# Expert products moved from phase 5 to phase 4, and the base product of the second tile moved into the output loop

## The chip, the cores and the metric

One Trainium2 chip, all 8 cores, one batch element per core, the same program on each. The metric is the device time of the slowest core in microseconds (us). A profile shows one execution on its slowest core. Below, PE is TensorE, DVE is VectorE, ACT is ScalarE, POOL is GpSimd and SP is SyncE.

## The reference

Per core x is 2048 x 1024. A layer of attention with random features is followed by a layer norm, then a feed-forward part that picks one of 8 experts per batch element, and a second layer norm:

```python
q, k, v = split_heads(x @ Wq.T + bq), split_heads(x @ Wk.T + bk), split_heads(x @ Wv.T + bv)
alpha = softmax(k @ W0 - 0.5 * sum(k * k), over all tokens and features)
N, D = einsum('bhlf,bhld->bhfd', alpha, v), alpha.sum(axis=2)
phi = softmax(q @ W0, axis=-1)
ctx = (phi @ N) / (phi @ D + 1e-6)
x = layernorm(x + ctx @ Wo.T + bo)
...
m1, m2 = x.mean(axis=1), (x * x).mean(axis=1)
idx = argmin(losses(m1, m2, disc_mu, disc_sigma), over the 8 experts)
h = relu(x @ down_W[idx] + down_b[idx])
a = h @ up_W[idx] + up_b[idx]
y = x @ base_W.T + base_b + a @ conv_W[idx].T + conv_b[idx]
x = layernorm(x + y)
```

## The kernel before

The program is written out by hand: each engine has one list of instructions that runs in the order of the Python code, and semaphores order the engines against each other. All matrices live in SBUF as bfloat16; GpSimd's DMAs convert from float32 on the way. `wg` holds two weight matrices at a time: its first half (`wg[:, 0:8192]`) wk, then wq, then the expert weights in turn, then the base weights; its second half wv and then wo.

The stages are: k for all tokens (L279), v (L320), then phase 3 (q, its features and their transposes, L354 to L413). **Phase 4** loops over c = 0..7, a pair of heads each: features of k (`p4` matmuls L551 and L557, in four groups, each followed by an exponential on ScalarE, L566), then 16 pairs of matmuls that sum features times v (L581, L589), and a few small steps that normalise the sums of the pair before (`p4_zpair`, `p4_recip`, `p4_bc`, `p4_ndb_evac`). **Phase 5** is a pipeline over the 16 tiles of 128 tokens with steps s = 0..19: `p5_A(s)` (L644, and 16 small ScalarE activations), `p5_B` (transposes), `p5_C_mm(s - 2)` (the output projection, L716 to L722, 20 matmuls), layer norm of tile s - 3, `p5_CW(s - 2)` (ScalarE copies the two PSUM banks of the projection away), `p5_D(s - 4)` (transposes, and statistics for the choice of expert). The token tiles for the residual come by DMA into four slots (`xslot`), reloaded when the projection of a slot's tile is done.

The choice of the expert is known only when all tokens are through phase 5. So that it needn't be waited for, the product of up_W and conv_W, 65 x 1024 ("expert product" below, `emit_me(e)`), is made for all eight experts in advance. Each needs 2048 KB of conv_W in `wg[:, 0:8192]` and 130 KB of up_W in `scr`, and consists of two halves of eight matmuls (L459, L456), the second waiting for ScalarE's copy of the first (L463). The result goes to DRAM (`mall_scratch`). The buffer is single, and the DMA of the next expert is issued at the end of `emit_me`:

```python
        def emit_me(e):
            wait("tensor", "gc", wct_gd[e])
            wait("tensor", "gw", wu_gd[e])
...
            if e + 1 < E:
                sched_wct_dma(e + 1, me_pe[e])
```

`sched_wct_dma` waits on GpSimd for the last matmul of product e and issues `wg<-wct` (L436) and `scr<-wuaug` (L438). `emit_me_next()` places the next product at its point of the code; `sched_wct_dma(0, pe_q_done)` starts the first transfer at the end of phase 3. In the kernel before, products 0 and 1 stand behind the head pairs c = 3 and c = 7 of phase 4, and products 2 to 7 in the steps s = 2, 4, ..., 12 of phase 5 (the calls at 14 and 16 find none left). Behind phase 4, GpSimd's list has `axD<-downw` and the four first token tiles.

After phase 5 come the losses and the choice. The base product of tile 0 (L875, L878) goes to banks 0 and 1; then the loss matmuls (L885 to L891), the minimum and the mask on VectorE, its broadcast (L904, L907, L911, L912), the bias of the chosen expert (L918, L920) and its sum with base_b (`rowstg`, L926, L928), a row of ones for the hidden layer (L931), the base product of tile 1 (L941, L944, banks 2 and 3), eight identities scaled by the mask (`mid128`, L949), with which matmuls select down_W (L970) and the expert product (L986); the hidden layer h in four parts (L1019); and the **output loop** over 16 tiles in alternate pairs of banks (L1050 to L1063, then statistics, scale and store). The loop waits, for tile lt, until ScalarE has emptied the banks of tile lt - 2 (L1090).

Of the kernel before, what the change touches and what calls it, by code (L numbers as in the profile page):

```python
# [9 lines left out]
AF = mybir.ActivationFunctionType  # L10
# [6 lines left out]
C = 8  # L17
# [16 lines left out]
AXB_H = 8192  # L34
AXB_MSEL = 10240
AXB_WDSEL = 11264
AXB_ROW = 11776
# [5 lines left out]
def build_program(dbg=()):  # L43
# [34 lines left out]
    with ExitStack() as ctx:  # L78
# [6 lines left out]
        axA = sb("axA", [128, 16384])  # L85
        axB = sb("axB", [128, 16384])
# [56 lines left out]
        def wait(eng, key, v):  # L143
            if v and v > 0:
                SCHED.append(("wait", eng, key, v))
                em(eng, lambda e, s=SEM[key], v=v: e.wait_ge(s, v))
# [379 lines left out]
        for c in range(C):  # L526
# [64 lines left out]
            if c >= 1:  # L591
                p4_bc(c - 1)
                p4_ndb_evac(c - 1)
            if c in (3, 7):
                emit_me_next()
        p4_dcol(C - 1)
        p4_zpair(C - 1)
# [205 lines left out]
        for s in range(LT + 4):  # L803
            if s < LT:
                p5_A(s)
            if 1 <= s <= LT:
                p5_B_mm(s - 1)
                p5_B_evac(s - 1)
            if 2 <= s <= LT + 1:
                p5_C_mm(s - 2)  # L810
            if 3 <= s <= LT + 2:
                p5_C_ln(s - 3)
            if 2 <= s <= LT + 1:
                p5_CW(s - 2)
            if 4 <= s <= LT + 3:
                p5_D(s - 4)
            if s in (2, 4, 6, 8, 10, 12, 14, 16):
                emit_me_next()
        ve_x2t_done = cnt["ve"]
        sc_x2_done = cnt["sc"]  # L820
# [48 lines left out]
        for oh in range(2):  # L869
            bank = pb[oh]  # L870
# [11 lines left out]
        for c in range(C):  # L882
# [38 lines left out]
                                                  convb_s[:, 512:1024],  # L921
                                                  start=True, stop=True), "pe")

        rowstg = axB[0:1, AXB_ROW:AXB_ROW + 1024]
        wait("vector", "pe", pe_bc2)
        emi("vector", lambda v: v.tensor_add(rowstg[0:1, 0:512], pb[5][0:1, 0:512],  # L926
                                             rows3b[0:1, 2048:2560]))
        ve_br = emi("vector", lambda v: v.tensor_add(rowstg[0:1, 512:1024],  # L928
                                             pb[6][0:1, 0:512],
                                             rows3b[0:1, 2560:3072]), "ve")  # L930
        ve_hone = emi("vector", lambda v: v.memset(  # L931
            axB[64:65, AXB_H:AXB_H + 2048], 1.0), "ve")

        wait("tensor", "ve", ve_mask)
        for oh in range(2):
            bank = pb[2 + oh]
            for kc in range(C):
                lhs = axC[:, kc * 2048 + 128: kc * 2048 + 256]
                rhs = wg[:, kc * 1024 + oh * 512: kc * 1024 + oh * 512 + 512]
                emi("tensor", lambda t, o=bank[:, 0:512], a=lhs, b=rhs,  # L940
                    st=(kc == 0): t.matmul(o, a, b, start=st, stop=False))  # L941
            emi("tensor", lambda t, o=bank[:, 0:512], a=identb_s[:],
                b=axA[:, 1024 + oh * 512:1024 + oh * 512 + 512]:
                t.matmul(o, a, b, start=False, stop=False))  # L944

        wait("vector", "ve", ve_mbc)
        mid128 = scr
        for e in range(E):
# [10 lines left out]

        wait("tensor", "ga", gd_dw)  # L960
        wait("tensor", "ve", ve_mid)
        wait("tensor", "ve", ve_br)
        wait("tensor", "sc", sc_x2_done)
        for c in range(C):
            for e in range(E):
                dwe = axD[:, AXD_DW + c * 512 + e * 64:AXD_DW + c * 512 + e * 64 + 64]
                emi("tensor", lambda t, o=pb[6][:, c * 64:c * 64 + 64],
                    a=mid128[:, e * 128:e * 128 + 128], b=dwe,
                    st=(e == 0), sp=(e == E - 1):
                    t.matmul(o, a, b, start=st, stop=sp),  # L970
                    "pe" if (c == C - 1 and e == E - 1) else None)
# [4 lines left out]
        for oh in range(2):  # L976
# [11 lines left out]
            msel_pe[oh] = cnt["pe"]  # L988
        wait("scalar", "pe", pe_wd)
        sc_wd = emi("scalar", lambda sc: sc.activation(  # L990
            axB[:, AXB_WDSEL:AXB_WDSEL + 512], pb[6][:, 0:512],
            AF.Identity, bias=0.0, scale=1.0), "sc")
        wait("scalar", "pe", msel_pe[1])
        emi("scalar", lambda sc: sc.activation(
# [4 lines left out]
            AF.Identity, bias=0.0, scale=1.0), "sc")  # L999
        dbg_out("wdsel", axB[:, AXB_WDSEL:AXB_WDSEL + 512], [("sc", sc_wd)])  # L1000

        dbg_out("msel", axB[0:65, AXB_MSEL:AXB_MSEL + 1024], [("ve", ve_br)])

        wait("tensor", "sc", sc_wd)
# [3 lines left out]
        for ltb in range(4):  # L1008
            if ltb - 1 in h_sc:
                wait("tensor", "sc", h_sc[ltb - 1])  # L1010
            for kc in range(C):
                lhs = axB[:, AXB_WDSEL + kc * 64:AXB_WDSEL + kc * 64 + 64]
                rhs = axC[:, kc * 2048 + ltb * 512: kc * 2048 + ltb * 512 + 512]
                if kc == C - 1:
                    pe_h = emi("tensor", lambda t, o=pb[5][0:64, 0:512], a=lhs, b=rhs:
                               t.matmul(o, a, b, start=False, stop=True), "pe")
                else:
                    emi("tensor", lambda t, o=pb[5][0:64, 0:512], a=lhs, b=rhs,
                        st=(kc == 0): t.matmul(o, a, b, start=st, stop=False))  # L1019
            wait("scalar", "pe", pe_h)  # L1020
            h_sc[ltb] = emi("scalar", lambda sc, ltb=ltb: sc.activation(
                axB[0:64, AXB_H + ltb * 512:AXB_H + ltb * 512 + 512],
                pb[5][0:64, 0:512], AF.Relu, bias=bdcol[:], scale=1.0), "sc")
        sc_h_done = cnt["sc"]
        dbg_out("hbuf", axB[0:65, AXB_H:AXB_H + 2048], [("sc", sc_h_done)])

# [6 lines left out]
        for lt in range(LT):  # L1033
# [6 lines left out]
                wait("tensor", "sc", o_sc[lt - 2])  # L1040
            for oh in range(2):
                bank = b0 if oh == 0 else b1
                if lt > 1:
                    for kc in range(C):
                        lhs = axC[:, kc * 2048 + lt * 128:
                                  kc * 2048 + lt * 128 + 128]
                        rhs = wg[:, kc * 1024 + oh * 512:
                                 kc * 1024 + oh * 512 + 512]
                        emi("tensor", lambda t, o=bank[:, 0:512], a=lhs, b=rhs,
                            st=(kc == 0): t.matmul(o, a, b, start=st, stop=False))  # L1050
                emi("tensor", lambda t, o=bank[:, 0:512], a=onesrow_s[:],
                    b=rowstg[0:1, oh * 512:oh * 512 + 512]:
                    t.matmul(o, a, b, start=False, stop=False))  # L1053
                if lt > 1:
                    emi("tensor", lambda t, o=bank[:, 0:512], a=identb_s[:],
                        b=axA[:, lt * 1024 + oh * 512:lt * 1024 + oh * 512 + 512]:
                        t.matmul(o, a, b, start=False, stop=False))
                ffn_pe[(lt, oh)] = emi("tensor", lambda t, o=bank[:, 0:512],
                                       a=axB[0:65, AXB_H + lt * 128:
                                             AXB_H + lt * 128 + 128],  # L1060
                                       b=axB[0:65, AXB_MSEL + oh * 512:
                                             AXB_MSEL + oh * 512 + 512]:
                                       t.matmul(o, a, b, start=False, stop=True), "pe")  # L1063
# [167 lines left out]
```

How the kernel before makes its waits and increments, by code:

```python
        def wait(eng, key, v):  # L143
            if v and v > 0:
                SCHED.append(("wait", eng, key, v))
                em(eng, lambda e, s=SEM[key], v=v: e.wait_ge(s, v))
# [1 line left out]
        def emi(eng, build, inckey=None, n=1):  # L148
            if inckey is None:
                SCHED.append(("op", eng, None, 0))
                em(eng, build)
                return None
            cnt[inckey] += n
            SCHED.append(("op", eng, inckey, n))
            em(eng, lambda e, b=build, s=SEM[inckey], n=n: b(e).then_inc(s, n))
            return cnt[inckey]
```

## Time and profile before

| | us |
|---|---|
| median of two runs (629.76 and 637.2) | 633.48 |
| profiled execution, its time | 622.96 |
| profiled execution, its span on the slowest core (7) | 621.4 |
| spans of the eight cores | 608.0 to 621.4 |
| TensorE matmuls busy | 478.0 (77%) |
| ScalarE busy | 243.2 (39%) |
| VectorE busy | 215.6 (35%) |

A share of busy time is an average over stages that have different limits; the start of the kernel and its end are dense matmuls, the middle is not. The granted clock of TensorE is given as a share of 2.4 GHz, so that 0.50 is 1.2 GHz. On the slowest core phase 4 goes from about 237 to 303 us, phase 5 from there to about 500 us, the choice and the hidden layer to 532.6 us, and the output loop to the end.

### The profile page before, as it was taken

To read this page: it belongs to the slowest core of one execution; us is meant where nothing else is said; L and a number is where in the kernel's file an instruction comes from. 1 tells how busy PE (TensorE), PEld (TensorE's weight loads), DVE (VectorE), ACT (ScalarE), POOL (GpSimd) and SP (SyncE) were. 2 spreads that over 40 slices of the span, in tenths; PEclk is the share of its full clock that TensorE was granted. 3 is DMA by queue.
4 is the path that set the end of the run, shared out by engine and by line. 5 is a ranking of instruction groups with operands and counts; after the bars stand their busy time and mean duration, and the time that the engine had idled before them with its cause. 6 is when DMAs were issued, how large, how long until landed. Compare 5 with 4: busy or idle time off the path is not lost.

```text
span 621.4 us, 8812 instructions; the slowest of 8 cores (608.0 to 621.4 us)
## 1 busy us (share of the span) xinstructions
PE 478.0 (77%) x2919; PEld 239.0 (38%) x2919; DVE 215.6 (35%) x581; ACT 243.2 (39%) x760; POOL 26.7 (4%) x54
## 2 busy tenths in 40 slices
PE   0589999997787776777617796696688577699994
PEld 0234444444444436756402343343344234233331
DVE  3000024445666663233200432442435561233332
ACT  0123310004556664332521873664757501323333
POOL 2020000000000000000200111011000000000000
PEclk9989999999999997596857998998889979799997
DMA  7669442007000006152394865955919100112222
GB/s 99 114 106 161 92 83 52 1 1 136 1 2 1 2 2 127 19 101 53 61 165 79 170 110 107 175 87 111 169 25 190 28 1 1 68 68 103 102 101 102
DMA packets 10429, 49.28 MB, mean 79 GB/s; under 512 B 1917, under 2 KB 3072, under 8 KB 7889
## 3 DMA queue, kind: packets, MB, share of 16 engines
q0 software_dynamic: 6864, 38.12, 35.6%
q1 hardware_dynamic: 3522, 10.60, 4.7%
q8 instruction: 25, 0.41, 0.3%
q14 instruction: 18, 0.15, 0.1%
HBM read 77.38 MB, written 9.45 MB: 140 GB/s over the span
## 4 chain that ended last, share of the span: by engine, by line
PE 56%; DMA 22%; ACT 8%; DVE 7%; issue 5%; POOL 1%; ACTq 0%; DVEq 0%; POOLq 0%
DMA scr<-wuaug 13%; PE pb L1050 8%; PE pb L320 8%; PE pb L279 6%; PE pb L459 5%; PE pb L354 4%; DMA axA<-xT 4%; DMA xstg<-xtok 4%; PE pb L716 3%; ACT scr L390 2%; ACT scr L395 2%; PE pb L581 2%; PE pb L551 2%; PE pb L1053 2%; DMA wg<-wk 2%
## 5 line engine op out<-in xcount | busy, mean ns | idle before, releaser
L716 PE MATMUL pb<-wg,axD 128*128 128x512 bf16 x256 | 62.5, 388 | 23.5 <-DMA xstg<-xtok 16.3
L390 ACT ACTIVATE scr<-pb,mxb 128x64 bf16<-128x64 f32 x128 | 42.2, 330 | 94.7 <-DVE mxb L385 94.7
L279 PE MATMUL pb<-axA,wg 128*128 128x512 bf16 x224 | 56.6, 395 | 24.7 <-DMA axA<-xT 23.2
L1050 PE MATMUL pb<-wg,axC 128*128 128x512 bf16 x224 | 54.6, 387 | 3.1 <-ACT iostg L1090 3.1
L354 PE MATMUL pb<-axA,wg 128*128 128x512 bf16 x224 | 53.6, 379 | 1.1 <-DVE axC L327 1.1
L459 PE MATMUL pb<-wg,scr 128*65 128x512 bf16 x112 | 32.4, 438 | 28.0 <-DMA scr<-wuaug 21.1
L320 PE MATMUL pb<-wg,axA 128*128 128x512 bf16 x224 | 53.6, 379 | 0.0
L667 ACT ACTIVATE axD<-pb,ddbuf 128x64 bf16<-128x64 f32 x128 | 46.8, 385 | 6.3 <-DVE ddbuf L656 5.9
L673 ACT ACTIVATE axD<-pb,ddbuf 128x64 bf16<-128x64 f32 x128 | 47.4, 391 | 0.0
L284 ACT ACTIVATE axD<-pb,smallsb 128x512 bf16<-128x512 f32 x32 | 22.0, 687 | 60.2 <-PE pb L276 60.2
L716 PEld LDWEIGHTS pb<-wg,axD 128*128 128x128 bf16 x256 | 24.6, 99 | 50.9 <-issue 27.4
L279 PEld LDWEIGHTS pb<-axA,wg 128*128 128x128 bf16 x224 | 22.4, 101 | 53.4 <-issue 29.5
L395 ACT ACTIVATE scr<-pb,mxb 128x64 bf16<-128x64 f32 x128 | 42.8, 334 | 0.0
L358 DVE TENSOR_SCALAR scr<-pb,smallsb 128x512 bf16<-128x512 f32 x32 | 24.0, 751 | 30.5 <-PE pb L351 30.5
L656 DVE RECIPROCAL ddbuf<-pb 128x6 f32<-128x6 f32 (+1 forms) x48 | 7.2, 179 | 78.7 <-PE pb L644 78.6
L1050 PEld LDWEIGHTS pb<-wg,axC 128*128 128x128 bf16 x224 | 22.1, 99 | 30.9 <-issue 5.5
L327 DVE TENSOR_TENSOR axC<-pb,bvbc 128x512 bf16<-128x512 f32 x32 | 22.1, 692 | 32.6 <-PE pb L317 32.6
L551 PE MATMUL pb<-w0pb,axD 128*128 128x128 bf16 x128 | 24.3, 271 | 11.7 <-DVE scr L533 10.0
L566 ACT ACTIVATE scr<-pb 128x512 bf16<-128x512 f32 x32 | 19.1, 597 | 36.1 <-PE pb L554 36.0
L320 PEld LDWEIGHTS pb<-wg,axA 128*128 128x128 bf16 x224 | 21.8, 98 | 26.6 <-issue 0.4
L1065 DVE BATCH_NORM_STATS2 lnst<-pb 128x6 f32<-128x512 f32 x16 | 11.2, 699 | 58.9 <-PE pb L1063 58.9
L463 ACT CAST scr<-pb 65x512 bf16<-65x512 f32 x16 | 9.3, 582 | 52.9 <-PE pb L456 40.1
(177 smaller groups left out, 741.3 us busy)
## 6 DMA issues: line engine op xcount, KB each, us to landing
wg<-wct POOLq DMA_DIRECT2D x8, 2048.0 KB, 15.9
out<-iostg SPq DMA_DIRECT2D x16, 512.0 KB, 2.6
axA<-xT POOLq DMA_DIRECT2D x4, 1024.0 KB, 13.4
wg<-wk POOLq DMA_DIRECT2D x2, 1024.0 KB, 10.4
wg<-wv POOLq DMA_DIRECT2D x1, 2048.0 KB, 27.9
wg<-wq POOLq DMA_DIRECT2D x1, 2048.0 KB, 14.2
wg<-wo POOLq DMA_DIRECT2D x1, 2048.0 KB, 15.6
xstg<-xtok POOLq DMA_DIRECT2D x8, 256.0 KB, 11.4
```

The costliest lines, as they stand in the source:

```text
L279: st=(kc == 0): t.matmul(o, a, b, start=st, stop=False))
L320: st=(kc == 0): t.matmul(o, a, b, start=st, stop=False))
L354: st=(kc == 0): t.matmul(o, a, b, start=st, stop=False))
L358: v.tensor_scalar(o, a, b, None, ALU.add), "ve")
L390: sc.activation(o, i_, AF.Exp, bias=b, scale=1.0))
L395: sc.activation(o, i_, AF.Exp, bias=b, scale=1.0), "sc")
L459: st=(kc == 0): t.matmul(o, a, b, start=st, stop=False))
L551: t.matmul(o, a, b, start=True, stop=False))
L667: sc.activation(o, i_, AF.Identity, bias=0.0, scale=r))
L673: sc.activation(o, i_, AF.Identity, bias=0.0, scale=r), "sc")
L716: st=(kc == 0): t.matmul(o, a, b, start=st, stop=False))
L1050: st=(kc == 0): t.matmul(o, a, b, start=st, stop=False))
```

## The change

Three things move. In phase 4 a product is placed behind every head pair from c = 1 on: products 0 to 6. In phase 5 only one is left, product 7 at s = 2. And before the output loop, the base product of tile 1 is no longer made ahead; the loop makes it. The row sums and the row of ones move behind the scaled identities on VectorE, and two results go to PSUM bank 3, which is now free (down_W's selection from bank 6, the hidden layer from bank 5).

```diff
@@ -591,7 +591,7 @@
             if c >= 1:
                 p4_bc(c - 1)
                 p4_ndb_evac(c - 1)
-            if c in (3, 7):
+            if c >= 1:
                 emit_me_next()
@@ -814,7 +814,7 @@
                 p5_CW(s - 2)
             if 4 <= s <= LT + 3:
                 p5_D(s - 4)
-            if s in (2, 4, 6, 8, 10, 12, 14, 16):
+            if s == 2:
                 emit_me_next()
@@ -921,28 +921,6 @@
-        rowstg = axB[0:1, AXB_ROW:AXB_ROW + 1024]
-        wait("vector", "pe", pe_bc2)
-        emi("vector", lambda v: v.tensor_add(rowstg[0:1, 0:512], pb[5][0:1, 0:512],
-                                             rows3b[0:1, 2048:2560]))
-        ve_br = emi("vector", lambda v: v.tensor_add(rowstg[0:1, 512:1024],
-                                             pb[6][0:1, 0:512],
-                                             rows3b[0:1, 2560:3072]), "ve")
-        ve_hone = emi("vector", lambda v: v.memset(
-            axB[64:65, AXB_H:AXB_H + 2048], 1.0), "ve")
-
-        wait("tensor", "ve", ve_mask)
-        for oh in range(2):
-            bank = pb[2 + oh]
-            for kc in range(C):
-                lhs = axC[:, kc * 2048 + 128: kc * 2048 + 256]
-                rhs = wg[:, kc * 1024 + oh * 512: kc * 1024 + oh * 512 + 512]
-                emi("tensor", lambda t, o=bank[:, 0:512], a=lhs, b=rhs,
-                    st=(kc == 0): t.matmul(o, a, b, start=st, stop=False))
-            emi("tensor", lambda t, o=bank[:, 0:512], a=identb_s[:],
-                b=axA[:, 1024 + oh * 512:1024 + oh * 512 + 512]:
-                t.matmul(o, a, b, start=False, stop=False))
-
         wait("vector", "ve", ve_mbc)
         mid128 = scr
@@ -959,12 +937,11 @@
         wait("tensor", "ve", ve_mid)
-        wait("tensor", "ve", ve_br)
         wait("tensor", "sc", sc_x2_done)
...
-                emi("tensor", lambda t, o=pb[6][:, c * 64:c * 64 + 64],
+                emi("tensor", lambda t, o=pb[3][:, c * 64:c * 64 + 64],
@@ -999,6 +976,15 @@
+        rowstg = axB[0:1, AXB_ROW:AXB_ROW + 1024]
+        wait("vector", "pe", pe_bc2)
+        emi("vector", lambda v: v.tensor_add(rowstg[0:1, 0:512], pb[5][0:1, 0:512],
+                                             rows3b[0:1, 2048:2560]))
...
@@ -1040,7 +1026,7 @@
             for oh in range(2):
                 bank = b0 if oh == 0 else b1
-                if lt > 1:
+                if lt > 0:
                     for kc in range(C):
```

On TensorE, at the end of the head pair c = 1 in phase 4 (L581 and its kin sum features times v, L505 is `p4_bc`, L551 opens the next pair, L459 and L456 are an expert product):

```order
 L585 MATMUL pb<-onescol_s,scr 128x1
 L505 MATMUL pb<-invz,indic_s 128x1
+L459 MATMUL pb<-wg,scr 65x512 x7
+L456 MATMUL pb<-wg,scr 65x512
+L459 MATMUL pb<-wg,scr 65x512 x7
+L456 MATMUL pb<-wg,scr 65x512
 L551 MATMUL pb<-w0pb,axD 128x128
 L557 MATMUL pb<-negmask_s,scr 128x128
```

A product now stands between the two pairs; the same piece is added behind c = 2, 4, 5 and 6, and was already there behind 3 and 7.

On POOL, from the end of phase 4 into phase 5 (L605 is the load for down_W's selection, L619 the first four token tiles, L726 a reload of a slot):

```order
 L438 DMA scr<-wuaug 128x520
+L436 DMA wg<-wct 128x8192
+L438 DMA scr<-wuaug 128x520
...
 L605 DMA axD<-downw 128x4096
 L619 DMA xstg<-xtok 128x1024 x2
 L619 DMA scr<-xtok 128x1024 x2
-L726 DMA xstg<-xtok 128x1024
-L436 DMA wg<-wct 128x8192
-L438 DMA scr<-wuaug 128x520
```

Five more pairs of expert transfers are issued ahead of `downw` and the first token tiles, one is left to wait in front of them as before, and none stands between the reloads of phase 5.

On DVE, between the broadcast of the mask and the output loop (L911 and L912 copy the mask; L949, now L927, is the eight scaled identities; L926, L928 and L931, now L981, L983 and L986, the rows):

```order
 L911 COPY maskbc<-pb 128x8
 L912 CAST mask<-pb 8x1
-L926 TENSOR_TENSOR axB<-pb,rows3b 1x512
-L928 TENSOR_TENSOR axB<-pb,rows3b 1x512
-L931 MEMSET axB 1x2048
-L949 TENSOR_SCALAR scr<-identb_s,maskbc 128x128 x8
...
+L927 TENSOR_SCALAR scr<-identb_s,maskbc 128x128 x8
+L932 TENSOR_TENSOR mtmp<-smallsb,maskbc 64x8
+L935 TENSOR_REDUCE bdcol<-mtmp 64x1
+L981 TENSOR_TENSOR axB<-pb,rows3b 1x512
+L983 TENSOR_TENSOR axB<-pb,rows3b 1x512
+L986 MEMSET axB 1x2048
```

The identities come first and the rows last.

## Rows read from the trace of the kernel before

**Rows 1.** Waits, whole span: engine, what waited, for what; us, times, longest.
```profile
PE pb L459 <- DMA scr<-wuaug: 21.1, 5, 4.6
...
PE pb L716 <- DMA xstg<-xtok: 16.3, 1, 16.3
```

**Rows 2.** Chain in order of time, phase 5: start, us, what.
```profile
362.88 16.10 DMA scr<-wuaug
379.23 3.17 PE pb L459 x7
...
386.56 16.08 DMA scr<-wuaug
```

**Rows 3.** GpSimd's timeline, issues of transfers 0 and 2: start, us, line.
```profile
236.76 0.54 POOL L438 DMA_DIRECT2D scr<-wuaug  x1
...
303.75 0.54 POOL L438 DMA_DIRECT2D scr<-wuaug  x1
```

**Rows 4.** DMA issues with us to landing: transfers 0 and 1; core 6's eight.
```profile
scr<-wuaug POOLq DMA_DIRECT2D x1, 130.0 KB, 15.2
...
scr<-wuaug POOLq DMA_DIRECT2D x1, 130.0 KB, 15.9
...
DMA to landing us min/median/max: 12.6/14.1/15.6
```

**Rows 5.** Windows of phase 4: stretch, us, busy by engine, granted clock, DMA share, GB/s.
```profile
256.00:264.10 8.10, 6.03 (x69) 5.44 (x69) 2.79 (x10) 2.39 (x4) 0.00 (x0) 0.56 0.01 2
...
269.00:275.00 6.00, 3.87 (x68) 3.36 (x66) 1.99 (x8) 2.66 (x5) 1.05 (x2) 1.00 0.73 110
```

**Rows 6.** TensorE's timeline: product 1 on core 7; a product on core 4.
```profile
298.02 1.70 PE L459 MATMUL pb<-wg,scr 128*65 128x512 bf16 x7
...
383.80 3.17 PE L459 MATMUL pb<-wg,scr 128*65 128x512 bf16 x7 [0.87 <-ACT scr L463]
```

**Rows 7.** TensorE's timeline, first and second projection of phase 5.
```profile
329.56 3.57 PE L716 MATMUL pb<-wg,axD 128*128 128x512 bf16 x8 [16.26 <-DMA xstg<-xtok]
...
342.13 1.89 PE L716 MATMUL pb<-wg,axD 128*128 128x512 bf16 x8
```

**Rows 8.** TensorE's timeline, projections of tiles 2, 12, 13 and 15.
```profile
348.94 1.89 PE L716 MATMUL pb<-wg,axD 128*128 128x512 bf16 x8 [0.99 <-ACT iostg L736]
...
464.31 1.89 PE L716 MATMUL pb<-wg,axD 128*128 128x512 bf16 x8 [0.81 <-ACT iostg L736]
...
471.67 1.89 PE L716 MATMUL pb<-wg,axD 128*128 128x512 bf16 x8 [1.11 <-ACT iostg L736]
...
484.96 1.89 PE L716 MATMUL pb<-wg,axD 128*128 128x512 bf16 x8 [0.88 <-ACT iostg L736]
```

**Rows 9.** Timeline between phase 5 and the output loop, VectorE and TensorE.
```profile
506.60 0.20 PE L885 MATMUL pb<-discw,mcols 128*1 128x8 f32 x2
...
509.25 0.14 DVE L912 CAST mask<-pb 8x1 bf16<-8x1 f32 x1
...
512.10 1.76 DVE L931 MEMSET axB<- 1x2048 bf16 x1 [0.48 <-issue]
...
513.90 1.39 DVE L949 TENSOR_SCALAR scr<-identb_s,maskbc 128x128 bf16<-128x128 bf16 x8
...
515.65 2.03 PE L970 MATMUL pb<-axD,scr 128*128 128x64 bf16 x64 [1.42 <-DVE bdcol L957]
...
532.62 0.37 PE L1053 MATMUL pb<-axB,onesrow_s 1*128 1x512 bf16 x1 [1.20 <-ACT axB L1021]
```

**Rows 10.** TensorE's timeline, start of the second and third tile of the loop.
```profile
533.88 0.39 PE L1053 MATMUL pb<-axB,onesrow_s 1*128 1x512 bf16 x1
...
538.29 3.57 PE L1050 MATMUL pb<-wg,axC 128*128 128x512 bf16 x8 [3.07 <-ACT iostg L1090]
```

**Rows 11.** Chain in order of time, the next two half tiles.
```profile
543.22 1.73 PE pb L1050 x8
545.80 1.73 PE pb L1050 x8
```

More of the change, by code:

```diff
@@ L990, in build_program @@
         sc_wd = emi("scalar", lambda sc: sc.activation(
-            axB[:, AXB_WDSEL:AXB_WDSEL + 512], pb[6][:, 0:512],
+            axB[:, AXB_WDSEL:AXB_WDSEL + 512], pb[3][:, 0:512],
             AF.Identity, bias=0.0, scale=1.0), "sc")
@@ L1000, in build_program @@
         dbg_out("wdsel", axB[:, AXB_WDSEL:AXB_WDSEL + 512], [("sc", sc_wd)])
+        rowstg = axB[0:1, AXB_ROW:AXB_ROW + 1024]
+        wait("vector", "pe", pe_bc2)
+        emi("vector", lambda v: v.tensor_add(rowstg[0:1, 0:512], pb[5][0:1, 0:512],
+                                             rows3b[0:1, 2048:2560]))
+        ve_br = emi("vector", lambda v: v.tensor_add(rowstg[0:1, 512:1024],
+                                             pb[6][0:1, 0:512],
+                                             rows3b[0:1, 2560:3072]), "ve")
+        ve_hone = emi("vector", lambda v: v.memset(
+            axB[64:65, AXB_H:AXB_H + 2048], 1.0), "ve")
         dbg_out("msel", axB[0:65, AXB_MSEL:AXB_MSEL + 1024], [("ve", ve_br)])
@@ L1014, in build_program @@
                 if kc == C - 1:
-                    pe_h = emi("tensor", lambda t, o=pb[5][0:64, 0:512], a=lhs, b=rhs:
+                    pe_h = emi("tensor", lambda t, o=pb[3][0:64, 0:512], a=lhs, b=rhs:
                                t.matmul(o, a, b, start=False, stop=True), "pe")
                 else:
-                    emi("tensor", lambda t, o=pb[5][0:64, 0:512], a=lhs, b=rhs,
+                    emi("tensor", lambda t, o=pb[3][0:64, 0:512], a=lhs, b=rhs,
                         st=(kc == 0): t.matmul(o, a, b, start=st, stop=False))
@@ L1022, in build_program @@
                 axB[0:64, AXB_H + ltb * 512:AXB_H + ltb * 512 + 512],
-                pb[5][0:64, 0:512], AF.Relu, bias=bdcol[:], scale=1.0), "sc")
+                pb[3][0:64, 0:512], AF.Relu, bias=bdcol[:], scale=1.0), "sc")
         sc_h_done = cnt["sc"]
@@ L1053, in build_program @@
                     t.matmul(o, a, b, start=False, stop=False))
-                if lt > 1:
+                if lt > 0:
                     emi("tensor", lambda t, o=bank[:, 0:512], a=identb_s[:],
```

## The prediction

> **What bounds the kernel now.** I read the table of waits first. TensorE's DMA waits in the middle of the kernel are five waits for `scr<-wuaug`, 21.1 us in total, and one of 16.3 us for `xstg<-xtok` [rows 1]. The first belongs to the expert products and the second stands behind one of their transfers in GpSimd's queue, so I followed the chain of waits in time there [rows 2]: a transfer of 16.10 us lands, one expert product (two halves of eight matmuls) runs, the next transfer is issued, and so on. `wg[:, 0:8192]` is a single buffer and `sched_wct_dma(e + 1)` waits for the last matmul of product e, so the loop is strictly serial whatever lies between. From issue to issue it takes 386.56 - 362.88 = 23.68 us, made of 16.10 us landing, 0.25 us to the first matmul and 7.33 us for the product and the next issue [rows 2]. Eight of these must happen. What a placement can choose is only which other work stands between two products. In phase 5 of the kernel before that is two whole steps, which leave TensorE waiting 21.1 / 5 = 4.2 us of the 23.7; the rest of the kernel (projections at the start, the base and output loop at the end) is TensorE back to back and is not touched, except at its entry.
>
> **Edit 1: a product after every head pair in phase 4.** The order shows seven products there where there were two. The queue of GpSimd issued transfer 0 at 236.76 and transfer 2, the first one that belongs to phase 5, at 303.75 [rows 3]: 67.0 us for eight head pairs and two products. A product at full clock ("warm" below, "cold" at half) costs 303.75 - 298.02 = 5.73 us [rows 3, 6], so eight pairs alone are 67.0 - 2 x 5.73 = 55.5 us, or 6.9 us each; the windows show one of 8.1 us at granted clock 0.56 and one of 6.0 us at 1.00 [rows 5]. Between two products there would now be one pair, 6 to 8 us, under a transfer of about 15 us. The transfers in phase 4 itself, with no token loads beside them, landed after 15.2 and 15.9 us on this core [rows 4]. They weren't waited for, since three or four pairs lay between. After the change they are: TensorE finishes the pair and then stands still for about 8 us each time, and neither VectorE nor ScalarE has anything later to do, since the tokens' phase begins only behind the last pair.
>
> One period becomes 15.6 us landing (between the 15.2 and 15.9 of [rows 4]) + 0.25 us + a product. The product costs 5.73 us at full clock; 7.33 us where TensorE came from a wait and ran its first eight at half clock (3.17 us for seven matmuls) [rows 2]; and some 1.5 us more, 8.8 us, where both halves are at half clock, as core 4 has it (3.17 us for the second seven too) [rows 6]. The wait before it grows from 4.2 to about 8 us, so I take 7.5 us. Period 15.6 + 0.25 + 7.5 = 23.35 us. Transfer 7 takes the place of transfer 2 as the last issue before phase 5: 236.76 + 7 x 23.35 = 400.2 instead of 303.75, **+96.5 us**. The bounds are 12.6 us landing with the warm product (18.6 us a period, +63.3 us), and 16.1 us with the cold one (25.15 us, +109.0 us) [rows 2, 4, 6].
>
> **Edit 2: phase 5 keeps one product, at step 2.** At the entry nothing changes. Behind transfer 7 the same GpSimd queue has the same `downw` and four token loads that stood behind transfer 2. The first output projection began at 329.56, 25.8 us after the issue [rows 3, 7], and it will again, because all of these have still to be moved. The product at step 2 stays too; the second projection began at 342.13 [rows 7]. From there on five products and their waits go. Before, the second to the sixteenth projection took 484.96 - 342.13 = 142.8 us [rows 7, 8]. Steps without a product are seen at two places: 348.94 - 342.13 = 6.81 us [rows 7, 8] and 471.67 - 464.31 = 7.36 us, where TensorE waited 1.11 us for ScalarE's copy of the projection [rows 8]. ScalarE is then late next: it must normalise one tile before it empties the banks of the next. I take 7.1 us for the twelve steps that have attention work, and 484.96 - 471.67 = 13.3 us for the last two: 98.5 us. **-44.3 us**, with bounds -47.8 (6.81) and -41.2 (7.36). The reloads of token tiles have four steps, 28 us, to land. The base weights and the reload of all products are issued at the same distance from the phase's end as before or earlier.
>
> The asymmetry is the point: phase 5 has 14 us of other work for a 16 us transfer and phase 4 has 7 us, so a product costs phase 4 23.35 - 6.9 = 16.4 us, where leaving phase 5 saves 44.3 / 5 = 8.9 us.
>
> **Edit 3: the entry to the last loop.** VectorE had its copy of the mask at 509.25, then the two row additions, a memset of 1.76 us and only then the eight masked identities (1.39 us from 513.90), and TensorE began `axD,scr` at 515.65 [rows 9]. Now the identities come first: 509.4 + 1.4 + 0.4 = 511.2, -4.4 us. The row work moves behind them, and TensorE's weight selection and hidden layer, 17 us until 532.6 [rows 9], cover its 3.2 us; nothing else is queued behind it on VectorE. The 18 matmuls of the second tile, which had filled TensorE's wait, go into the loop. There TensorE was idle for 3.07 us before the third tile at 538.29 [rows 10], and came back at half clock: 543.22 - 538.29 = 4.9 us for a half tile, against 545.80 - 543.22 = 2.6 us for the next [rows 10, 11]. The second tile starts at 533.88 and takes two halves of 2.6 us, to 539.1, so the third starts 0.8 us later but at full clock, 2.3 us shorter: -1.5 us. Against that, with the 18 matmuls gone, TensorE has only small work from 506.6 [rows 9] to 511.2. The loop shows that such a pause can cost the clock [rows 10]; if it falls here, the 64 selection matmuls and part of the next 16 run at half rate. I take +2.7 us, from 0 to +5.5. Sum **-3.2 us**, bounds -5.9 and +2.5 (the clock stays low and the loop gains nothing).
>
> **A price from the skill.** The shortest transfer of the weights lands after 12.6 us, those in phase 4 after 15.2 and 15.9 us [rows 4]. The Trainium skill, "DMA: Bandwidth & Descriptors", section "Anatomy of one DMA — SWDGE (gpsimd) path", fits such a transfer by 2.0 us plus bytes over 436e3 per us; as an estimate that is 6.8 us for 2048 KB. By that price the pair would hide the transfer and the change would gain. This case's trace doesn't agree, and the sum goes by the trace.
>
> **Sum.** +96.5 - 44.3 - 3.2 = +49.0 us. The profiled execution has a span of 621.4 us and a time of 622.96 us; the two other runs gave 629.76 and 637.2 us. The profiled one is the fastest of three, so I add to the mean of the three, 630.0 us: **679 us**.
>
> **Rivals.**
> 1. *The transfers hide under the pairs after all* (the other side). One mechanism: a transfer that lands in under 6.9 us. Then phase 4 is 55.5 + 7 x 5.73 = 95.6 us, +28.6 us, and the total is +28.6 - 44.3 - 3.2 = -18.9 us: **611 us**. It begins to win where 7 periods equal 67.0 + 47.5 us, a period of 16.3 us, a landing of 8.6 us. For it speaks only that no token load competes in phase 4; against it, the two transfers there had none and took over 15 us, and the shortest seen is 12.6 us [rows 4]. Chance 0.03.
> 2. *Fast landings and a warm clock.* All at 12.6 us and 5.73 us: +63.3 - 47.5: **646 us**. Core 6's median is 14.1 us [rows 4], but the slowest core sets the time. Chance 0.06.
> 3. *Cold clock in phase 4 and landings as in phase 5*: +109.0 - 44.3 - 0: **695 us**. For it: the phase falls to clock 0.56 even now with pairs in a row [rows 5]. Chance 0.13.
> 4. *Phase 5 gives back less*, because ScalarE never gets the pauses in which it caught up: 8.5 us a step would take 16.8 us off the gain: **696 us**. Against it, steps in a row measured 7.36 us at most [rows 8]. Chance 0.05.
>
> **Chances and range.** The forecast has 0.73; these four have 0.27. From 660 (14.1 us landing and a product of 6.3 us, a period of 20.65 us and +77.6 us) to 697 us holds the forecast, rival 4 and nearly all of rival 3: some 0.85. A measurement of this kernel tells about 2%, 13 us, from no change. Only rival 1 is below that: faster 0.03, within 2% 0.02 (a landing near 9 us), slower 0.95.
>
> **What would show it.** In the profile after, phase 4 should be about 163 us long instead of 67, with seven waits for `scr<-wuaug` of 5 to 10 us each and a period of 22 to 25 us; the page's TensorE row should drop to half in eight or ten of its slices. Phase 5's steps should be 6.8 to 7.4 us, bounded by ScalarE. `axD,scr` should start some 11 us after the base tile instead of 15.7, with its 64 matmuls at 2 us (warm) or nearer 4 (cold), and the loop should show no pause before the third tile. The prediction falls if the landing in phase 4 is far from 15.6 us, or if a phase 5 step is above 8 us.

## The result and the profile after

| | before | changed |
|---|---|---|
| median, us | 628.57 (10 runs, 623.0 to 637.2) | 677.15 (11 runs, 671.5 to 681.99) |
| profiled execution, us | 622.96 | 671.7 |
| spans of the cores, us | 608.0 to 621.4 | 653.5 to 670.1 |

The ratio is 1.078, with a 95% interval of 1.074 to 1.082: the changed kernel is slower by 48 us. The prediction was 679 us, in a range of 660 to 697. Some executions of every kernel here are slower by some per cent, at a lower granted clock on one die; the medians are over all runs and the ratios over the others alone, so the two can differ by about 1%.

Here are the first lines of the page of the changed kernel: totals, then TensorE's busy share and granted clock in 40 slices.

```profile
span 670.1 us, 8810 instructions; the slowest of 8 cores (653.5 to 670.1 us)
...
PE 485.8 (72%) x2919; PEld 236.5 (35%) x2919; DVE 213.8 (32%) x581; ACT 242.7 (36%) x760; POOL 26.7 (4%) x54
...
PE   0779999987788765336533542699888758799995
...
PEclk9979999999999977577567865699999966999998
```

TensorE does the same 2919 matmuls. From the 15th slice on its row is at 2 to 6 tenths for twelve slices, with the clock at 5 to 8 tenths: that is the longer phase 4, with a transfer waited for before each product, and phase 5's entry.

The waits show the same from the other side. The columns are those of [rows 1].

```profile
PE pb L459 <- DMA scr<-wuaug: 72.4, 7, 12.8
...
PE pb L716 <- DMA xstg<-xtok: 14.3, 1, 14.3
PE pb L716 <- ACT iostg L736: 12.3, 14, 1.8
```

Five waits of 21.1 us became seven of 72.4 us. The wait for the first token tile is about what it was (16.3 us), as the same queue stands before it. In the steps of phase 5 the wait that is left is the one for ScalarE, 0.9 us a step.

The chain of waits in phase 4, in order of time, answers to [rows 2]:

```profile
286.86 14.57 DMA scr<-wuaug
301.71 3.17 PE pb L459 x7
...
306.17 3.17 PE pb L459 x7
...
310.83 14.18 DMA scr<-wuaug
325.25 3.17 PE pb L459 x7
...
329.71 3.17 PE pb L459 x7
...
334.37 13.32 DMA scr<-wuaug
```

Each period is a transfer, then a product of two halves, then the next issue. Both halves take 3.17 us for seven matmuls, which is half clock; in [rows 2] only the first did. The period from 310.83 to 334.37 is 23.54 us, as it was in phase 5 before. What stands under the transfer is now one head pair, as TensorE's timeline of this period shows:

```profile
313.92 0.38 PE L505 MATMUL pb<-invz,indic_s 2*128 2x1 f32 x2
325.25 3.17 PE L459 MATMUL pb<-wg,scr 128*65 128x512 bf16 x7 [10.95 <-DMA scr<-wuaug]
```

The pair ended at 314.3, and TensorE stood still for 10.95 us. From the end of the product before it at 309.8 this pair took 4.5 us, and the other pairs that follow a product took 4.3 to 4.4 us. In the kernel before, pairs in a row waited for VectorE's squares for the next pair (L533), and these waits are gone, as VectorE makes the squares while the product runs or is waited for. First the row of before, then of the changed kernel:

```profile
PE pb L551 <- DVE scr L533: 10.0, 6, 1.8
```

```profile
PE pb L551 <- DVE scr L533: 1.0, 1, 1.0
```

So a pair covers less of the transfer than the 6.9 us of the prediction. The period doesn't change by it, since the landing sets when the product starts. GpSimd's timeline bounds the phase, and answers to [rows 3]:

```profile
238.82 0.54 POOL L438 DMA_DIRECT2D scr<-wuaug  x1
...
399.79 0.54 POOL L438 DMA_DIRECT2D scr<-wuaug  x1
```

Seven periods make 399.79 - 238.82 = 161.0 us, 23.0 us each. The two traces, cut at the same points of the program, give the whole account (us, slowest core of each):

| stretch | before | changed | difference | forecast |
|---|---|---|---|---|
| start to the issue of transfer 0 | 236.8 | 238.8 | +2.1 | 0 |
| to the last issue ahead of phase 5 | 67.0 | 161.0 | +94.0 | +96.5 |
| to the second projection | 38.4 | 36.7 | -1.7 | 0 |
| to the sixteenth projection | 142.8 | 98.0 | -44.8 | -44.3 |
| to the base product of tile 0 | 15.0 | 15.0 | 0.0 | 0 |
| to the second half of the third tile | 43.3 | 42.8 | -0.5 | -3.2 |
| to the end | 78.2 | 77.8 | -0.3 | 0 |
| span | 621.4 | 670.1 | +48.7 | +49.0 |

The points after the second row are these starts in TensorE's timeline of the changed kernel, which answer to [rows 7, 8], and for the second half of the third tile a start in the chain of waits, which answers to [rows 11]:

```profile
436.46 1.89 PE L716 MATMUL pb<-wg,axD 128*128 128x512 bf16 x8
...
443.27 1.89 PE L716 MATMUL pb<-wg,axD 128*128 128x512 bf16 x8 [0.99 <-ACT iostg L736]
...
534.49 1.89 PE L716 MATMUL pb<-wg,axD 128*128 128x512 bf16 x8 [1.27 <-ACT iostg L736]
...
549.47 3.21 PE L875 MATMUL pb<-wg,axC 128*128 128x512 bf16 x8 [2.33 <-DVE mstat L799]
...
560.30 3.57 PE L947 MATMUL pb<-axD,scr 128*128 128x64 bf16 x64 [0.65 <-DVE mtmp L932]
563.68 7.02 PE L963 MATMUL pb<-axB,scr 65*65 65x512 bf16 x16
...
589.52 1.89 PE L1036 MATMUL pb<-wg,axC 128*128 128x512 bf16 x8
```

```profile
592.26 1.73 PE pb L1036 x8
```

The first step without a product takes 443.27 - 436.46 = 6.81 us, and the waits for ScalarE stand at the rows' ends. The last four rows of the timeline are the entry to the loop. The selection matmuls begin 549.47 to 560.30, 10.8 us after the base tile, where they began 15.7 us after it, but they take 3.57 us instead of 2.03 [rows 9], and the sixteen behind them 7.02 us: all at half clock. The third tile starts at 589.52 without a pause and at full clock.

### The profile page after: what moved, and what is told of

Same layout as the page of the kernel before. It is cut to its first block, busy times and chain, and to the rows that moved or that the text cites. A ratio compares the mean times of both kernels' runs of the same rounds, so it can differ in the third digit from the quotient of the medians.

```text
span 670.1 us, 8810 instructions; the slowest of 8 cores (653.5 to 670.1 us)
## 1 busy us (share of the span) xinstructions
PE 485.8 (72%) x2919; PEld 236.5 (35%) x2919; DVE 213.8 (32%) x581; ACT 242.7 (36%) x760; POOL 26.7 (4%) x54
## 4 chain that ended last, share of the span: by engine, by line
PE 54%; DMA 24%; ACT 10%; DVE 5%; issue 5%; POOL 1%; ACTq 0%; DVEq 0%; POOLq 0%
DMA scr<-wuaug 15%; PE pb L1036 8%; PE pb L320 7%; PE pb L716 7%; PE pb L459 6%; PE pb L279 6%; DMA axA<-xT 4%; PE pb L354 4%; DMA xstg<-xtok 3%; ACT scr L390 2%; ACT scr L395 2%; PE pb L1039 2%; PE pb L1043 1%; DMA wg<-wk 1%; PE pb L413 1%
## 5 line engine op out<-in xcount | busy, mean ns | idle before, releaser
L459 PE MATMUL pb<-wg,scr 128*65 128x512 bf16 x112 | 42.9, 547 | 79.6 <-DMA scr<-wuaug 72.4
L279 PE MATMUL pb<-axA,wg 128*128 128x512 bf16 x224 | 58.7, 406 | 24.5 <-DMA axA<-xT 24.4
L1036 PE MATMUL pb<-wg,axC 128*128 128x512 bf16 x240 | 56.7, 379 | 0.0
L354 PE MATMUL pb<-axA,wg 128*128 128x512 bf16 x224 | 53.6, 379 | 1.1 <-DVE axC L327 1.1
L459 PEld LDWEIGHTS pb<-wg,scr 128*65 128x65 bf16 x112 | 15.4, 150 | 102.1 <-issue 99.1
L395 ACT ACTIVATE scr<-pb,mxb 128x64 bf16<-128x64 f32 x128 | 42.8, 334 | 0.0
L279 PEld LDWEIGHTS pb<-axA,wg 128*128 128x128 bf16 x224 | 22.9, 103 | 55.0 <-issue 32.1
L354 PEld LDWEIGHTS pb<-axA,wg 128*128 128x128 bf16 x224 | 20.4, 98 | 20.8 <-issue 1.5
## 6 DMA issues: line engine op xcount, KB each, us to landing
wg<-wct POOLq DMA_DIRECT2D x8, 2048.0 KB, 14.4
```

The costliest lines, as they stand in the source:

```text
L395: sc.activation(o, i_, AF.Exp, bias=b, scale=1.0), "sc")
```

## The experiments

The twelve kernels ran in three groups, on three chips, each beside the kernel before. Its medians there were 627.9, 628.5 and 634.7 us, so ratios are compared where there are any.

**The two halves of the change.** `entry_only` is the kernel before with edit 3, `place_only` the changed kernel without it:

```diff
-            if c >= 1:
+            if c in (3, 7):
                 emit_me_next()
...
-            if s == 2:
+            if s in (2, 4, 6, 8, 10, 12, 14, 16):
                 emit_me_next()
```

That is `entry_only` against the changed kernel; `place_only` has the opposite lines against the kernel before.

> The kernel before with edit 3 alone (products placed as before). My theory, by what the changed kernel's trace shows at this place: the identities come about 4.5 us earlier, but the 64 selection matmuls and the 16 that follow run at half clock (+5 us), and the loop's pause goes; net -0.7 us, 628 us against 628.6, ratio 0.995 to 1.002. Rival (the prediction's own figure for the edit): the clock stays at full rate, -3 to -6 us, ratio 0.990 to 0.995.

> The changed kernel with edit 3 undone: only the products' places differ from before. My theory: the whole loss is here, +48 to +50 us, 677 to 679 us, ratio 1.075 to 1.080. Rival: part of the loss comes from the entry to the last loop; then under +44 us, ratio below 1.07.

`entry_only` gave 625.66 us, ratio 0.997 (0.993 to 1.001); `place_only` 676.4 us, ratio 1.080 (1.073 to 1.087). The loss is in the places of the products, whole. Edit 3 can't be told from nothing, nor the expected -0.7 us from a gain of 2 or 3 us. In `entry_only`'s trace the clock came back sooner than in the changed kernel's. These are TensorE's rows on its core 4:

```profile
509.20 2.99 PE L947 MATMUL pb<-axD,scr 128*128 128x64 bf16 x64 [0.91 <-DVE mtmp L932]
512.01 4.28 PE L963 MATMUL pb<-axB,scr 65*65 65x512 bf16 x16
```

The 80 matmuls took 7.1 us here, on all eight cores within 0.1, and 10.4 us on the slowest core of the changed kernel, against 5.5 in the kernel before. In the changed kernel they ranged from 7.1 us (cores 3 and 6) to 10.4 us. What the edit wins by an earlier start it loses in part, by a varying amount, to the clock.

**The identities alone.** `identities_first` is the kernel before with VectorE's order changed and the base product of tile 1 left where it was:

```diff
-        rowstg = axB[0:1, AXB_ROW:AXB_ROW + 1024]
-        wait("vector", "pe", pe_bc2)
...
         ve_bd = emi("vector", lambda v: v.tensor_reduce(
             bdcol[:], mtmp[0:64, 0:8], AX.X, ALU.add), "ve")
 
+        rowstg = axB[0:1, AXB_ROW:AXB_ROW + 1024]
+        wait("vector", "pe", pe_bc2)
```

> The kernel before with only the order on VectorE changed at the entry to the last loop: scaled identities first, then the row sums, then the row of ones; the base product of tile 1 stays where it was and fills TensorE's wait. Theory: the selection matmuls start right behind that base product, 14.3 us after the base tile of tile 0 began instead of 15.7, and at full clock (64 in 2.0 us): -1.3 us, more than edit 3 whole brings. Rival: the clock falls here too, 64 in 3.5 us, nothing gained.

Its time was 630.83 us, ratio 1.012 (1.000 to 1.024): no gain that the time of the whole program can show. TensorE's timeline shows the mechanism:

```profile
500.52 3.57 PE L875 MATMUL pb<-wg,axC 128*128 128x512 bf16 x8 [2.33 <-DVE mstat L799]
...
514.28 2.03 PE L970 MATMUL pb<-axD,scr 128*128 128x64 bf16 x64
516.15 3.62 PE L986 MATMUL pb<-axB,scr 65*65 65x512 bf16 x16
...
537.15 3.57 PE L1050 MATMUL pb<-wg,axC 128*128 128x512 bf16 x8 [2.20 <-ACT iostg L1090]
```

The selection starts 13.8 us after the base tile and runs at full clock, since the base product of tile 1 kept TensorE busy up to it. The third tile starts 36.6 us after the base tile, 38.35 before [rows 10]: 1.7 us in the trace, less than what the runs resolve. Why the measured ratio lies at or above 1 is open; nothing in this edit accounts for it.

**Is it the transfer?** `half_transfer` and `quarter_transfer` load half and a quarter of each expert's weights into the same buffer; all matmuls stay, and for the rest of their sum they read what lies in the buffer. They leave out part of the work and serve only to vary the size of the transfer.

```diff
-                wg[:, 0:8192], wct[:, e * 8192:(e + 1) * 8192]), "gc", 16)
+                wg[:, 0:4096], wct[:, e * 8192:e * 8192 + 4096]), "gc", 16)
```

> The changed kernel with half of each expert's 2048 KB loaded (4 of 8 column blocks; the other four blocks of the product use what lies in the buffer, so the expert product is wrong in half of its sum; all matmuls stay). Theory of the serial chain: a transfer lands after 7.5 to 8 us, just behind the head pair of 6 to 8 us, the period falls from 23.0 to about 14.5 us, 7 periods give back 60 us and the queue at phase 5's entry another 7: about 610 us, faster than the kernel before (ratio 0.96 to 0.98). Rival (the loss is TensorE's cold clock or the copies and waits within a product, not the transfer): the period stays above 20 us and the time above 650 us.

> The changed kernel with a quarter of each expert's weights loaded (512 KB; three quarters of each product's sum use what lies in the buffer, so the expert product is wrong). Half the bytes landed after 10 us instead of 14.4. If a landing is 5.7 us plus 4.3 us per 1024 KB, a quarter lands after 7.8 to 8 us; if it is proportional below some size, after 5 us. The period then is the head pair (5.5 to 8 us) or the landing, plus a product of 6 to 8 us: 14 to 15.5 us, and the time 605 to 618 us.

The half gave 625.26 us, ratio 1.000 (0.996 to 1.003), and the quarter 605.64 us in a single run. So the direction is the chain's: 1024 KB less a transfer take back the whole loss. But 610 us had been expected for the half, from a landing of 7.5 to 8 us. It was 8.3 to 8.9 us in the medians of seven cores and 10.0 on core 1, the slowest. The landings, by the rows of the DMA issues (KB, median us to landing), first of the half, then of the quarter:

```profile
wg<-wct POOLq DMA_DIRECT2D x8, 1024.0 KB, 10.0
```

```profile
wg<-wct POOLq DMA_DIRECT2D x8, 512.0 KB, 6.7
```

In the changed kernel 2048 KB took 14.4 us. Halving the bytes saved 4.4 us of 14.4, halving them again 3.3. The half kernel's period was (362.04 - 237.53) / 7 = 17.8 us by GpSimd's timeline, 5.2 us shorter than 23.0. That is 36.5 us over phase 4. Another 5.3 us came at phase 5's entry (31.4 us to the second projection instead of 36.7), as a smaller transfer stands ahead of the token tiles there. The kernel still waited 40.8 us in seven waits, as the landing of 10.1 us is longer than a pair. The half kernel's issues of transfers 0 and 7:

```profile
237.53 0.54 POOL L438 DMA_DIRECT2D scr<-wuaug  x1
...
362.04 0.54 POOL L438 DMA_DIRECT2D scr<-wuaug  x1
```

The quarter kernel's period was (346.43 - 237.60) / 7 = 15.5 us. Its landing of 6.9 us was still longer than a pair, by its row of waits:

```profile
PE pb L459 <- DMA scr<-wuaug: 21.1, 6, 4.9
```

The rival for this pair, that the period wouldn't follow the transfer, is refuted.

**Is it the clock?** Of the fourteen halves of products in phase 4, eleven ran at half clock, wholly or for the most part. Two kernels fill TensorE's wait with useless matmuls into a free bank, 20 and 48 behind each pair:

```diff
             if c >= 1:
+                for j in range(48):
+                    emi("tensor", lambda t: t.matmul(
+                        pb[4][:, 0:512], identb_s[:], axC[:, 0:512],
+                        start=True, stop=True))
                 emit_me_next()
```

> The changed kernel with 20 more matmuls of 128x512 into an unused bank behind each head pair from c = 1 on, in the time in which TensorE waits for the transfer. They do nothing but keep TensorE busy for 4.3 us at full clock or 8.5 us at half. Theory: the transfer sets when a product starts, so they cost nothing; the products, 8.3 us each on average in the changed kernel's trace, come nearer to the 5.7 us at full clock, and the whole time falls by 7 to 17 us, to 660 to 670 us. Rival 1 (the clock of the products is worth nothing, since only the transfer counts): 677 us, ratio unchanged. Rival 2 (the filler is late and delays the product): above 680 us.

> The changed kernel with 48 idle-time matmuls (128x512 into an unused bank) behind each head pair from c = 1 on, instead of the 20 of the run before, which ended 6.6 us before the transfer landed and left the products at half clock. 48 take 10.4 us at full clock and should end within 1 us of the landing. Theory (cold products are part of the period): most products run at full clock, 5.7 to 6.5 us instead of 8.3, and 7 periods lose 12 to 18 us: 660 to 665 us. Rival 1 (the clock falls all the same, or the filler is late by what it wins): 672 us or more, no gain. Rival 2 (transfer only): period unchanged with warm products, since the landing stretches.

With 20 the time was 673.65 us, ratio 1.078 (1.072 to 1.084): as the changed kernel, no gain. TensorE's timeline of `warm_filler` shows why this is no verdict on the clock:

```profile
311.43 4.49 PE L596 MATMUL pb<-axC,identb_s 128*128 128x512 bf16 x20
322.57 3.17 PE L459 MATMUL pb<-wg,scr 128*65 128x512 bf16 x7 [6.64 <-DMA scr<-wuaug]
```

The filler ran at full clock and ended at 315.9; 6.64 us later the product began cold all the same. I had placed it at the wrong end of the wait. With 48 the filler reached the landing:

```profile
342.78 10.53 PE L596 MATMUL pb<-axC,identb_s 128*128 128x512 bf16 x48
353.24 1.67 PE L459 MATMUL pb<-wg,scr 128*65 128x512 bf16 x7
...
356.00 1.67 PE L459 MATMUL pb<-wg,scr 128*65 128x512 bf16 x7 [0.87 <-ACT scr L463]
```

Four of the seven products of phase 4 ran wholly warm on this core. The time was 664.45 us, ratio 1.047 (1.039 to 1.055) against the changed kernel's 1.078: by the ratios 19 us back, by the medians 13 us, through added work. But on this core, the slowest of the profiled execution, phase 4 didn't get shorter, by GpSimd's timeline:

```profile
237.97 0.54 POOL L438 DMA_DIRECT2D scr<-wuaug  x1
...
398.63 0.54 POOL L438 DMA_DIRECT2D scr<-wuaug  x1
```

That is 160.7 us against 161.0. The products were faster, but the median landing of `scr<-wuaug` was 16.2 us here against 14.5 in the changed kernel, and the filler held up the first product by about 4 us. Over all eight cores the same stretch, from the issue of transfer 0 to that of transfer 7, was (us):

| core | 0 | 1 | 2 | 3 | 4 | 5 | 6 | 7 | mean |
|---|---|---|---|---|---|---|---|---|---|
| changed | 157.0 | 161.0 | 157.8 | 165.5 | 154.8 | 163.0 | 159.9 | 153.0 | 159.0 |
| filler_48 | 152.7 | 160.7 | 147.6 | 153.2 | 148.7 | 153.6 | 146.4 | 150.3 | 151.7 |

In `place_only`, with the products in the changed kernel's places and no filler, the mean was 160.6. So the cold clock was part of the loss: with the filler a period is 1.0 us shorter in the mean of the cores, 1.9 us on the core that gained most (core 6, all products warm), and nothing on core 1. The second rival, that the landing stretches, holds in full on core 1, where the median rose by 1.7 us; on the other cores it moved by -0.4 to +1.4 us and took only part of the gain. Why it stretches isn't shown, and the two kernels ran in different groups of runs. The landing sets when a product starts, and the clock how long it then takes before the next transfer may start: both are terms of the one period.

**Can the chain be broken?** With a single buffer, transfer and product exclude each other. The second half of `axA` is unused from the end of phase 3 until tile 8 of the first layer norm. `two_buffers` is the changed kernel with odd experts there, on semaphores of their own, and each product issuing the transfer of the next but one:

```diff
+        def wbuf(e):
+            return axA[:, 8192:16384] if e % 2 else wg[:, 0:8192]
...
-            if e + 1 < E:
-                sched_wct_dma(e + 1, me_pe[e])
+            if e + 2 < E:
+                sched_wct_dma(e + 2, me_pe[e])
...
         sched_wct_dma(0, pe_q_done)
+        sched_wct_dma(1, 0)
```

> The changed kernel with a second buffer for the expert weights: odd experts go to the second half of axA, free in phase 4, with semaphores of their own, and each product issues the transfer of the product after next. Places of the products as in the changed kernel. Theory (the loss is the serial chain transfer, product, transfer): transfers run behind each other, a period is the longer of one transfer, 14 to 15 us, and pair plus product, 12.6 us, so transfer 7 is no longer behind product 6 and phase 4 is 105 to 110 us long instead of 161; the first projection comes soon after: 605 to 625 us, ratio 0.96 to 0.995 to before. Rival (the loss is bandwidth, eight transfers in a short phase): phase 4 stays above 140 us and the time above 650 us.

It gave 616.27 us, ratio 0.979 (0.964 to 0.995). With the changed kernel's own places of the products it is 60 us faster than the changed kernel and some 2% faster than the kernel before. Phase 4, from the issue of transfer 0 (GpSimd's timeline) to the last step behind product 6 (TensorE's timeline), took 355.78 - 236.25 = 119.5 us, where the changed kernel took 399.26 - 238.82 = 160.4 us to the same step:

```profile
236.25 0.54 POOL L444 DMA_DIRECT2D scr<-wuaug  x1
```

```profile
355.78 0.35 PE L513 MATMUL pb<-invz,indic_s 2*128 2x1 f32 x2 [0.41 <-DVE invz L508]
```

That is longer than the 105 to 110 us expected, but far from the rival's 140. The part of the loss that came from taking turns is gone. Six waits for transfers, 32.3 us, remain: the transfers now queue behind one another, and their median landing, counted from the issue, is 19.4 us into `wg` and 20.6 us into `axA`.

**Places for two buffers.** `two_buffers_spread` puts products behind c = 1, 3, 4, 5, 7 and at s = 2, 4, 6. `two_buffers_early_tokens` adds the loads of the first two token tiles ahead of transfer 0, and moves down_W's load to the end of phase 5. `early_tokens_only` has these two moves of loads on the kernel before, with one buffer. `two_buffers_best` is `two_buffers_early_tokens` with c = 2, 4, 5, 6, 7.

```diff
+        for lt0 in range(2):
+            xsd[lt0] = emi("gpsimd", lambda g, lt=lt0: g.dma_start(
+                xstg[:, lt * 1024:lt * 1024 + 1024], xtok_t[lt]), XSEM[lt0], 16)
         sched_wct_dma(0, pe_q_done)
...
-            if c >= 1:
+            if c in (1, 3, 4, 5, 7):
                 emit_me_next()
```

> Two buffers, and the products where their transfers have landed: five in phase 4 behind c = 1, 3, 4, 5, 7 and three in phase 5 at s = 2, 4, 6. Theory: in phase 4 the transfers land every 15 us and the pairs and products take 12.6 to 20 us between them, so TensorE waits little; phase 4 about 85 to 90 us, phase 5 from the second projection on about 98.5 + 3 x 5.7 = 116 us instead of 142.8: total 605 to 615 us. Rival (the phase 5 steps with a product have waits of their own beside the transfer): 620 us or more.

> As two_buffers_spread, and the first two token tiles are loaded ahead of the expert transfers at the start of phase 4 (their slots are free then), while the load for down_W goes behind the last product. Theory: the first projection doesn't wait for its token tile (16 us of TensorE's wait in the kernel before), 8 to 14 us less than two_buffers_spread: 593 to 603 us. Rival (the wait only moves on to the next expert transfer, which stood behind in the same queue): within 3 us of two_buffers_spread.

> The kernel before with one edit: the first two token tiles are loaded at the start of phase 4, ahead of expert transfer 0, and down_W's load goes behind the last product. One buffer, products where they were. Theory: product 2 stood ready in its buffer from about 319 us and was held up by the first projection until 337, so the whole chain of phase 5 starts 12 to 17 us earlier: 612 to 617 us, ratio 0.97 to 0.98. Rival (the chain of transfers takes the wait over, and the end of phase 5 doesn't move): ratio above 0.99.

> The two-buffer kernel with early token tiles, products in phase 4 behind c = 2, 4, 5, 6, 7 instead of 1, 3, 4, 5, 7. Theory: its two waits for transfers, 16.2 us together (9.6 us the longest, at c = 1), mostly go, since two pairs more stand before the first product and transfer 1 fills the queue meanwhile: 580 to 586 us, ratio 0.92 to 0.935 to before. Rival (the wait moves to a later product, the eight transfers of 15 us being the bound of the phase): within 3 us of 592 us.

| kernel | median, us | ratio to before (95%) |
|---|---|---|
| two_buffers_spread | 608.45 | 0.974 (0.965 to 0.983) |
| two_buffers_early_tokens | 592.15 | 0.949 (0.939 to 0.959) |
| early_tokens_only | 617.65 | 0.971 (0.961 to 0.981) |
| two_buffers_best | 590.74 | 0.931 (0.925 to 0.937) |

`two_buffers_spread` came out as expected, but it isn't told apart from `two_buffers` by its ratio; its first projection waited 15.9 us for its token tile. `early_tokens_only` confirms that the first projection's wait stood in front of the chain: its TensorE timeline has the first projection at 312.96 and product 2 at 321.35, against 329.56 [rows 7] and 336.7 before.

```profile
312.96 3.19 PE L717 MATMUL pb<-wg,axD 128*128 128x512 bf16 x7 [0.35 <-issue]
...
321.35 1.67 PE L459 MATMUL pb<-wg,scr 128*65 128x512 bf16 x7 [2.01 <-DMA scr<-wuaug]
```

The edit alone is worth 3%, and with two buffers it took off 16 us, so the rival of a wait that only moves on is refuted. What the later load of down_W adds to that was not run by itself. `two_buffers_best` missed its 580 to 586 us, though its ratio is within the expected 0.92 to 0.935. Its median is 1.4 us below that of `two_buffers_early_tokens`, in another group of runs, and its trace has three waits for transfers where the other had two of 16.2 us:

```profile
PE pb L466 <- DMA scr<-wuaug: 13.6, 3, 8.1
```

Most of the wait stayed, as its rival said. By the ratios the two kernels differ by 2%, by the medians not at all, and they ran on two chips, on which the kernel before differed by 1%: whether the one is faster than the other is open. Both beat the kernel before by 5 to 7% and the changed kernel by about 85 us.

## Why the prediction was right

**The bound.** It was read from a chain in which each transfer began when the product before it ended. The placement experiments and the two buffers show that this exclusion is the cause: the loss went when the buffer doubled, with the products in the same places.

**Edit 1, +96.5 us forecast, +94.0 measured.** The form of the sum is right, but two of its terms were off in opposite directions, and that they nearly cancel is luck. The landing was 14.4 us on average over seven transfers, not 15.6, which is 8 us less over phase 4. I had taken the two landings of phase 4 on a core whose transfers were slow through the whole trace: its median for `wg<-wct` was 15.9 us where core 6 had 14.1 [rows 4], and the shortest landing of that trace was 12.4 us, on core 2, not 12.6. The product cost (161.0 - 101.0) / 7 = 8.6 us with the 0.25 us gap, so 8.3 us, not 7.5, which is 6 us more: four of the seven ran both halves at half clock. The price for that stood in the prediction (8.8 us, rival 3), but I weighted it too low for waits of 10 us where before they had been 4. The wait itself was mis-sized too, 5.1 to 12.8 us where the signs named 5 to 10, because a pair took 4.4 us and not 6.9. No term of the sum rests on it, but the asymmetry was larger than written. The periods ran from 20.7 to 25.2 us.

**Phase 5's entry, no change forecast, -1.7 us.** The first token tile landed 22.7 us after its issue instead of 24.6. The queue was the same; transfers were a little faster.

**Edit 2, -44.3 us forecast, -44.8 measured.** The fourteen steps took (534.49 - 436.46) / 14 = 7.0 us each, where 7.1 and, for the last two, 6.65 had been assumed. ScalarE was the next limit as forecast, in 14 waits of 0.9 us; the pauses that went were not needed for anything, which refutes rival 4.

**Edit 3, -3.2 us forecast, -0.5 us measured.** This is the term with the largest miss for its size. The start moved as forecast (10.8 us after the base tile against a forecast of about 11) and the loop brought its 1.5 us, as the pause before the third tile went. But the clock fell for all 80 matmuls and for the first part of the hidden layer: +4.9 us for the 80, where I had taken +2.7, in a range of 0 to +5.5, and +1.0 us for the hidden layer, which had no term. The upper bound given for the edit, +2.5 us, doesn't follow from its terms: -4.4 + 5.5 with nothing from the loop is +1.1. `identities_first` shows that the base product of tile 1 had kept the clock up, by being dense work in the wait.

**The rival on the other side** needed landings under 8.6 us to begin to win, and under 6.9 us for its 611 us. `quarter_transfer`, with a landing of 6.9 us, was at 605.64 us in a single run. The numbers are close, but not by that rival's account. Phase 4 was 108.8 us there and not 95.6: a pair covered less than the rival took, so that six products still waited, and some ran at half clock. Phase 5's entry, to the second projection, took about 28 us instead of 38.4, which the rival had left as it was. The direction held, and the price only in total. The size fit by which 2048 KB would land in 6.8 us (the Trainium skill, "DMA: Bandwidth & Descriptors", section "Anatomy of one DMA — SWDGE (gpsimd) path") matched here only what a quarter of the bytes took. The 2048 KB are what is written; the source is float32, so 4096 KB are read, and by the same fit, as an estimate, these would take 11.6 us, which is less than the 14.4 measured as well.

## What to carry to other kernels

Where work waits for its own transfer on a single buffer, the time from one use to the next is at least transfer plus work. Count the other work that can be put between two uses, and place them where that is at least as long as the transfer. Phase 5 had about 14 us under a 16 us transfer; phase 4 had 7 by the prediction and 4.4 as measured, and that told the sign of this change. A second buffer in space that is dead in that phase took away the whole loss of a bad placement. A wait at the head of a serial chain, like the first token tile here, is paid for by everything behind it: taking it away was worth 3%, with one buffer.

## What the runs showed of the hardware

- A landing did not scale with its size, with all eight cores loading. On the slowest core of each run it was 14.4 us for 2048 KB, 10.0 for 1024 KB and 6.7 for 512 KB (medians of `wg<-wct`; KB as written): each halving saved a third. The medians of the eight cores were 13.3 to 14.6, 8.3 to 10.0 and 5.9 to 6.7 us.
- TensorE was busy at full clock for 4.49 us, idle for 6.64 us and back at half clock (`warm_filler`); with 0 to 0.39 us of idleness between the filler and the product it stayed at full (`filler_48`). Useless matmuls in front of the products were worth 2 to 3% of the whole time here, by medians and ratios; on the slowest core of the profiled execution they left phase 4 as long as it was.
- Medians of the time to landing differ between cores of one execution (13.4 to 14.7 us over the eight cores of the changed kernel), and the slowest core is among those with the longest; which core that is differs between the kernels.
